# Cross-attention with a gated FFN on one core: K turned by VectorE in blocks of 32 and ordered through DRAM

## What was changed

After the first iteration, VectorE scales K in place in PSUM, turns it there in blocks of 32x32 into the tile that held khat (k_blocks), a DMA writes that to a DRAM scratch of the cell, and four DMAs read it back into kT with the blocks in order. VectorE then multiplies kT by the norm weights in place. TensorE turns K only in the first iteration. The layout of kT changes: the 128 keys of a head lie in four runs of 32, 512 bytes apart from start to start, and the scores read them so. The K and V products wait for the block transpose where they waited for the multiply. The diff, cut:

```diff
         p_blocks = part(GRP)
-        kT = kT_all.rearrange("p (c b h k) -> p c b h k", c=CELLS, h=2, b=NB)
+        kT = kT_all.rearrange("p (c i b h k) -> p c i b h k", c=CELLS, i=4, h=2, b=NB)
+        k_blocks = khat_all
         khat = khat_all.rearrange("p (b h d) -> p b h d", h=2, b=NB)
...
-        def k_turn(it, s):
-            if isinstance(it, int) and it == 0 and 1 <= s <= CELLS:
-                return s - 1, s - 1, k_bank(True, s - 1)
+        def first_turn(it, s):
+            return s - 1 if isinstance(it, int) and it == 0 and 1 <= s <= CELLS else None
+        def k_written(it, s):
             if s > CELLS and not is_last(it):
-                return it * CELLS + (s - 1), s - 5, k_bank(False, s - 5)
+                return it * CELLS + (s - CELLS), s - 5
             if s == 0 and not (isinstance(it, int) and it == 0):
-                return it * CELLS + 3, 3, k_bank(False, 3)
+                return it * CELLS, 3
             return None
-        def k_taken(it, s):
-            if isinstance(it, int) and it == 0 and 1 <= s <= CELLS:
-                return k_turn(it, s)
+        def k_read(it, s):
             if s > CELLS + 1 and not is_last(it):
-                return it * CELLS + (s - 2), s - 6, k_bank(False, s - 6)
+                return it * CELLS + (s - 5), s - 6
             if s < 2 and not (isinstance(it, int) and it == 0):
-                return it * CELLS + 2 + s, 2 + s, k_bank(False, 2 + s)
+                return it * CELLS + (s - 1), 2 + s
+            return None
+        def k_weighted(it, s):
+            if s < CELLS and not (isinstance(it, int) and it == 0):
+                return it * CELLS + (s - 3), s
             return None
...
+            def put_k(turned, cell):
+                sp.wait_ge(k_blk, turned)
+                sp.dma_start(k_dram[cell], k_blocks).then_inc(k_out, 16)
+            def get_k(turned, cell):
+                sp.wait_ge(k_out, turned * 16)
+                for j in range(4):
+                    src = k_dram[cell].rearrange("(i k) (j x) -> j k i x", i=4, j=4)
+                    sp.dma_start(kT_all[j * 32:(j + 1) * 32, cell * 512:(cell + 1) * 512].rearrange("k (i x) -> k i x", i=4),
+                                 src[j]).then_inc(k_in, 16)
+            def counted(of):
+                return of if of is None or isinstance(of[0], int) else (sp.snap(of[0]), of[1])
             def unit_loads(it, s):
+                written, read = counted(k_written(it, s)), counted(k_read(it, s))
                 if since(it, s, 1):
...
                     coming = []
+                if read:
+                    get_k(*read)
                 for where, j in coming[:1]:
                     load_piece(where, j)
+                if written:
+                    put_k(*written)
                 if since(it, s, 2):
...
                 act_e.wait_ge(k_done, n + 1)
+                if not isinstance(n, int) or n > CELLS:
+                    act_e.wait_ge(k_out, n * 16 - CELLS * 16)
                 for b in range(NB):
...
-            def k_turned(n, c, bank):
-                dve.wait_ge(tk_done, n + 1)
-                V.tensor_scalar(kT[:, c, :, :, :].rearrange("p b h k -> p (b h k)"), bank, kw, None, ALU.mult).then_inc(kT_set, 1)
+            def first_turned(c):
+                dve.wait_ge(tk_done, c + 1)
+                V.tensor_scalar(kT_all[:, c * 512:(c + 1) * 512].rearrange("p (i x k) -> p x i k", i=4, x=2 * NB),
+                                k_bank(True, c).rearrange("p (x i k) -> p x i k", x=2 * NB, i=4), kw, None, ALU.mult).then_inc(kT_set, 1)
+            def weigh_k(turned, c):
+                dve.wait_ge(k_in, turned * 64)
+                t = kT_all[:, c * 512:(c + 1) * 512]
+                V.tensor_scalar(t, t, kw, None, ALU.mult).then_inc(kT_set, 1)
...
                 dve.wait_ge(k_pow, n + 1)
-                V.tensor_tensor(khat[:, :, :, :], by_pair(bank),
+                V.tensor_tensor(khat[:, :, :, :] if isinstance(n, int) and n < CELLS else by_pair(bank), by_pair(bank),
                                 ssk[:, 2, :].rearrange("p (b h) -> p b h", h=2).unsqueeze(3).to_broadcast([P, NB, 2, HD]),
                                 ALU.mult).then_inc(k_set, 1)
+            def turn_kb(n, bank):
+                dve.wait_ge(k_set, n + 1)
+                turn_blocks(bank, k_blocks).then_inc(k_blk, 1)
...
                         turn_p(i - 2)
-                    if taken and start and s <= CELLS:
-                        k_turned(*taken)
+                    if first_turn(it, s) is not None:
+                        first_turned(first_turn(it, s))
                     sum_q(i)
...
                         v_low(it, s)
+                    if k_weighted(it, s):
+                        weigh_k(*k_weighted(it, s))
                     if new:
                         scale_k(new[0], new[2])
+                        if not start or s >= CELLS:
+                            turn_kb(new[0], new[2])
                     for step in chain_steps.get((it, s), ()) if isinstance(it, int) else ():
...
-            def turn_k(n, c, bank):
-                pe.wait_ge(k_set, n + 1)
+            def turn_k(c):
+                pe.wait_ge(k_set, c + 1)
+                bank = k_bank(True, c)
                 for k in range(2 * NB):
...
                 for r in range(GRP):
-                    last = mm(ps_s[:, r * HD:(r + 1) * HD], qT[:, r * P:(r + 1) * P], kT[:, c, r // 2, hh, :], start=True, stop=True)
+                    last = mm(ps_s[:, r * HD:(r + 1) * HD], qT[:, r * P:(r + 1) * P], kT[:, c, :, r // 2, hh, :], start=True, stop=True)
                 last.then_inc(s_done, 1)
...
                             pe.wait_ge(vlo_set, it * CELLS + CELLS)
+                        elif start and s == 5:
+                            pe.wait_ge(kT_set, CELLS)
                         else:
-                            pe.wait_ge(kT_set, it * CELLS + (s - 1))
+                            pe.wait_ge(k_blk, it * CELLS + (0 if s == 5 else s - 5))
                         ahead = s >= CELLS and isinstance(it, int) and it % ITS == ITS - 1
...
                             pe.wait_ge(w_lo_set, it * TURNS + 4 - FIRST_LO)
-                            pe.wait_ge(kT_set, it * CELLS + 3)
+                            pe.wait_ge(k_blk, it * CELLS - 1)
                         else:
...
```

More of the change, by code:

```diff
@@ L40, with flamingo_block @@
     ROWS += _n
-def flamingo_block(nc, x, ctx_rows, g_xattn, g_ffn, wq, wk, wv, wo, qnw, knw, gate_w, gate_b, w1, b1, w2, b2, consts, x2_dram, p_dram, q_dram, out):
+def flamingo_block(nc, x, ctx_rows, g_xattn, g_ffn, wq, wk, wv, wo, qnw, knw, gate_w, gate_b, w1, b1, w2, b2, consts, x2_dram, p_dram, q_dram, k_dram, out):
     fp32, f32r, i32 = mybir.dt.float32, mybir.dt.float32r, mybir.dt.int32
@@ L224, in flamingo_block @@
             "q_squared", "q_eps", "q_rsqrt", "qhat_set", "q_blocks_turned", "q_out", "qT_in"))
-        k_sq, k_eps, k_pow, k_set = (sem(n) for n in ("k_squared", "k_eps", "k_rsqrt", "khat_set"))
+        k_sq, k_eps, k_pow, k_set, k_blk, k_out, k_in = (sem(n) for n in ("k_squared", "k_eps", "k_rsqrt", "khat_set", "k_blocks_turned", "k_out", "kT_in"))
         vhi_set, vlo_set, kT_set = (sem(n) for n in ("v_hi_set", "v_lo_set", "kT_set"))
@@ L1288, in iteration @@
                     i = it * UNITS + s
-                    new, taken = k_new(it, s), k_taken(it, s)
+                    new = k_new(it, s)
                     if since(it, s, 2):
                         row_max(i - 2)
-                    if taken and not (start and s <= CELLS):
-                        k_turned(*taken)
                     if since(it, s, 5):
@@ L1626, in iteration @@
                     if is_last(it) and s == 5:
-                        pe.wait_ge(kT_set, it * CELLS + CELLS)
+                        pe.wait_ge(k_blk, it * CELLS)
                     elif is_last(it) and s > 5:
@@ L1639, in iteration @@
                         turn_into(first_bank[0][s + 1], y[:, CELLS + s + 1, :], ctx_t)
-                    if k_turn(it, s):
-                        turn_k(*k_turn(it, s))
+                    if first_turn(it, s) is not None:
+                        turn_k(first_turn(it, s))
                     new = k_new(it, s)
@@ L1820 @@
     args.append(nc.dram_tensor("q_scratch", (2, P, PIECE), mybir.dt.float32, kind="Internal").ap())
+    args.append(nc.dram_tensor("k_scratch", (CELLS, P, PIECE), mybir.dt.float32, kind="Internal").ap())
     args.append(nc.dram_tensor("out", (B, S, D), mybir.dt.float32, kind="ExternalOutput").ap())
```

## What the kernel has to compute

```python
# x: (32, 64, 512), ctx: (32, 64, 512); 32 query heads, 8 KV heads, head size 128
def rms_norm(x, w):
    return x * lax.rsqrt(mean(square(x), axis=-1, keepdims=True) + 1e-6) * w

kv = concatenate([context, latents], axis=1)          # 128 rows for each batch
q = (latents @ Wq).reshape(...).transpose(0, 2, 1, 3)
k = (kv @ Wk).reshape(...).transpose(0, 2, 1, 3)
v = (kv @ Wv).reshape(...).transpose(0, 2, 1, 3)
q, k = rms_norm(q, q_norm_w), rms_norm(k, k_norm_w)
scores = einsum('bhgqd,bhkd->bhgqk', qg, k) / sqrt(128)
out = einsum('bhgqk,bhkd->bhgqd', softmax(scores), v)
x = x + tanh(g_xattn) * (out @ Wo)                    # latents = layernorm(x)
x = x + tanh(g_ffn) * moe_ffn(layernorm(x))           # 3 experts, the best 2 for each batch
```

## Where the time went without the edit

| | |
|---|---|
| median of 3 executions | 1633.59 us (1632.84 to 1634.32) |
| the profiled execution | 1638.42 us, span 1636.6 us, mean granted clock 0.983 |
| TensorE busy, matmuls | 1575.1 us (96%) |
| TensorE weight loads (overlap the matmuls) | 1391.4 us (85%) |
| VectorE, ScalarE, GpSimd busy | 1195.8 (73%), 901.1 (55%), 660.9 us (40%) |
| DMA | 254.56 MB, mean 156 GB/s |
| chain that ended last | TensorE 82%, VectorE 7%, DMA 3% |

### Profiler output for the unedited kernel

How to read it: one execution, slowest core, us unless ns; L and a number is a source line. 1 busy time by engine, 2 the same in 40 slices (tenths; PEclk the granted TensorE clock), 3 DMA queues, 4 the chain that set the end, 5 groups by cost and what they waited for, 6 DMA issues and landing times.

```text
span 1636.6 us, 32348 instructions
## 1 busy us (share of the span) xinstructions
PE 1575.1 (96%) x9420; PEld 1391.4 (85%) x9420; DVE 1195.8 (73%) x2355; ACT 901.1 (55%) x3415; POOL 660.9 (40%) x613
## 2 busy tenths in 40 slices
PE   5899999999999999999999999999999987799998
PEld 5888888888888888888888888888888875688886
DVE  5576676767878787877778777787877775597765
ACT  3554656555555555555555565556565554455443
POOL 4353544444444444544545454444444443300000
PEclk8999999999999999999999999999999998999999
DMA  4455555555565555556555555566555554411111
GB/s 163 146 176 165 175 172 168 172 174 174 174 197 170 173 171 171 173 165 193 190 175 166 179 167 174 165 192 194 165 189 166 165 167 152 142 41 45 45 45 30
DMA packets 260167, 254.56 MB, mean 156 GB/s; under 512 B 30944, under 2 KB 178656, under 8 KB 260064
## 3 DMA queue, kind: packets, MB, share of 16 engines
q1 hardware_dynamic: 240624, 219.12, 44.2%
q10 hardware_dynamic: 19440, 34.15, 5.6%
HBM read 177.08 MB, written 76.09 MB: 155 GB/s over the span
## 4 chain that ended last, share of the span: by engine, by line
PE 82%; DVE 7%; DMA 3%; issue 2%; POOL 2%; SPq 2%; ACT 1%; DVEq 0%; POOLq 0%; ACTq 0%
PE ps_kv L1520 8%; PE ps_kv L1521 8%; PE ps_kv L1522 8%; PE ps_q L1520 7%; PE ps_q L1522 7%; PE ps_q L1521 7%; PE ps_y L1520 7%; PE ps_y L1521 7%; PE ps_y L1522 6%; PE ps_s L1566 6%; PE ps_o L1520 3%; PE ps_o L1521 2%; PE ps_o L1522 2%; PE ps_kv L1540 1%; PE ps_tq L1527 1%
## 5 line engine op out<-in xcount | busy, mean ns | idle before, releaser
L668 POOL TENSOR_TENSOR w_lo<-raw,w_hi 128x512 fp32r<-128x512 f32 x316 | 406.9, 1293 | 246.4 <-ACT w_hi L749 246.2
L1520 PE MATMUL ps_kv<-w_hi,kvt_hi 128*128 128x256 f32 x1032 | 300.6, 291 | 9.2 <-DVE work L1015 9.2
L663 POOL TENSOR_TENSOR ssq<-ssq,half 128x4 f32<-128x4 f32 x128 | 140.7, 1099 | 399.7 <-DVE ssq L989 399.7
L1521 PE MATMUL ps_kv<-w_lo,kvt_hi 128*128 128x256 f32 x1032 | 295.1, 286 | 0.0
L1522 PE MATMUL ps_kv<-w_hi,kvt_lo 128*128 128x256 f32 x1032 | 294.9, 286 | 0.0
L770 ACT ACTIVATE parts<-ps_o 128x512 fp32r<-128x512 f32 x128 | 76.5, 598 | 339.2 <-PE ps_o L1522 331.9
L794 ACT ACTIVATE ps_tp<-ps_s,nmax 128x128 f32<-128x128 f32 x512 | 173.7, 339 | 89.5 <-DVE nmax L1034 89.5
L1520 PE MATMUL ps_y<-w_hi,parts 128*128 128x512 f32 x512 | 207.9, 406 | 10.2 <-DVE parts L1010 5.8
L1520 PEld LDWEIGHTS ps_kv<-w_hi,kvt_hi 128*128 128x128 f32 x1032 | 200.0, 194 | 13.1 <-DVE work L1015 10.2
L1520 PE MATMUL ps_q<-w_hi,kvt_hi 128*128 128x512 f32 x504 | 209.6, 416 | 1.3 <-DVE kvt_lo L985 0.7
L1521 PE MATMUL ps_y<-w_lo,parts 128*128 128x512 f32 x512 | 204.7, 400 | 0.0
(11 more groups left out here) (339 smaller groups left out, 3455.0 us busy)
## 6 DMA issues: line engine op xcount, KB each, us to landing
raw<-in_L_xattn_Wq SPq DMA_DIRECT2D x128, 256.0 KB, 3.1
q_scratch<-work ACTq DMA_DIRECT2D x128, 256.0 KB, 2.4
work<-q_scratch SPq DMA_DIRECT2D x512, 64.0 KB, 2.1
raw<-in_L_xattn_Wo SPq DMA_DIRECT2D x128, 256.0 KB, 3.1
p_scratch<-work SPq DMA_DIRECT2D x128, 256.0 KB, 2.0
work<-p_scratch SPq DMA_DIRECT2D x512, 64.0 KB, 2.2
raw<-in_L_xattn_Wk SPq DMA_DIRECT2D x30, 256.0 KB, 3.1
raw<-in_L_xattn_Wv SPq DMA_DIRECT2D x30, 256.0 KB, 2.9
```

The source lines that it names most:

```text
L663: pow_ = lambda out, a, n: nc.gpsimd.tensor_tensor(out, a, half[:, 0:n], ALU.pow)
L668: nc.gpsimd.tensor_tensor(piece_home(w_lo, it, j), raw_piece(it, j), as_fp32(piece_home(w_hi, it, j)), ALU.subtract).then_inc(w_lo_set, 1)
L1520: mm(out, a_hi_, b_hi_, start=k == 0, stop=False)
L1521: mm(out, a_hi_, b_lo_, start=False, stop=False)
```

## Expected

The prediction took TensorE to bound the kernel where the change acts: 1633.6 us, less 26 us for the transposes removed, plus 1 us for new short waits, gives 1608.6 us, range 1604 to 1617 us.

## On the chip

Slower: a run takes 2.3% more time than it did.

The changed kernel takes 1671.85 us (1668.68 to 1676.14) against 1633.95 us on the same chip: a ratio of 1.023, 95% interval 1.0202 to 1.0258, slower by 38 us. The work that was meant to go is gone: TensorE has 9180 matmul instructions in place of 9420. The profiled execution took 1672.71 us, with a span of 1670.9 us.

The account below looks back on a forecast made before the run.

Parts of the forecast that it names:

- TensorE sets the time, and only less work for it saves time: From 400 to 1300 us: TensorE busy 898.11 of 900 us, so time comes off only if it gets less to do.
- Each cell's four transposes cost TensorE 0.44 us, 26 us in all: TensorE's turn of K in 60 cells after the first iteration: removing it saves about 0.44 us each, 26 us.
- The scores read K in runs of 32 values for free: Scores' matmuls on TensorE: reading K in runs of 32 values was taken to add no time.
- The strongest way to the other side: Scores' moving operand read at half rate: 960 matmuls, about 0.1 us more each, up to 96 us, about 1704 us.
- VectorE's 31 us more are off the path: VectorE's block transposes and multiplies for 60 cells: 31 us more, 1227 of about 1608 us, off the path.
- The bank of a K product comes free no later than before: PSUM bank of a K product: claimed to come free no later than before the change.
- K comes one to three units before its scores, so neither a write nor a read should be waited for; 1 us for new short waits: K's DMA write and reads: K early by one to three units of 10 us, no waits expected, 1 us left.

## Afterwards

### Why the prediction was wrong

The prediction said 1608.6 us, faster by 25 us; measured were 1671.85 us, slower by 38 us. The main cause of the slowdown: K's five transfers in each cell's units go through SyncE's one in-order queue, which also brings weights, Q, P and context rows and had 3.2 us of slack (time in which it waits for engines) in a unit of 10 us. They and the later landing of P's write behind them use it up, and TensorE then waits for data that the change never touched. Of TensorE's 29.3 us of waits in 200 to 1200 us, 17.2 are for such data. Another 11.7 us are for VectorE, about half of them by a second coupling: ScalarE writes its squares of the next K into the tile that K's write to DRAM reads, has to wait for that write, and VectorE waits for the squares. With the squares written elsewhere the waits for VectorE were 5.9 us, but those for transfers 28.6. Leaving the five transfers out, with all the rest of the change (the scores then use the K of the first iteration), gave 1626.16 us. Keeping them and their bytes, but issuing them while the queue waits for P's write anyway, with ScalarE's scratch moved so that K's later write holds nobody up, gave 1626.79 us. Either of these two repairs alone gave no gain: the new order took 1706.68 us (K's write then lands later, and TensorE waits 50 us in 200 to 1200 us for a VectorE that waits for the squares), the moved scratch 1678.43 us. Even with the loss gone the forecast of 1608.6 us would have been missed by 18 us.

**TensorE sets the time, and only less work for it saves time.** True of the kernel before (898.11 of 900 us busy). After the change it was 873.58 of 900.

**Each cell's four transposes cost TensorE 0.44 us, 26 us in all.** Right in kind, a little large. Where no wait intervened (K's transfers left out, or both repairs) an iteration took 81.3 us in place of 82.8: 1.5 us for four cells, 0.38 us each, 23 us in all.

**The scores read K in runs of 32 values for free.** Right within what the traces show. The eight matmul instructions of a unit's scores take 0.81 us up to the start of the next product, before and after. The strongest way to the other side that the prediction named, a halved rate there, didn't happen.

**VectorE's 31 us more are off the path.** Right in the steady iterations, not shown for the rest. VectorE's busy time rose by 1225.3 - 1195.8 = 29.5 us. With its added work in and K's transfers out, the iterations between waits still took 81.3 us each, but the profiled span fell by 12 us (the median by 8), not by 23. Of the rest, 3.3 us are one wait of TensorE for VectorE, which itself had waited 6.5 us for ScalarE, and ScalarE had stood still for a reason that no run shows. The start is 3.4 us longer, as TensorE waits 28.8 us for VectorE in the first 200 us in place of 25.4; whether VectorE's added work does that was not tested. The end is 3.2 us longer, cause open. So even the repaired kernel is only 0.4% faster than before.

**The bank of a K product comes free no later than before.** Right from 200 to 1200 us: none of TensorE's waits there stands before a K or V product.

**K comes one to three units before its scores, so neither a write nor a read should be waited for; 1 us for new short waits.** This is the step that failed: 1 us was left for new waits, and TensorE waited 29.3 us in 200 to 1200 us alone, before 1.9 us. The step asked whether K itself would be late, and TensorE's waits list no K. It didn't ask what the queue would do to the transfers behind K's; a DMA share of 0.56, which the prediction had before it, says nothing about the queue's order. The timeline of SyncE's queue before (start us, us, instruction), one unit:

```profile
833.11 0.36 SPq L465 DMA_DIRECT2D raw<-in_L_xattn_Wq  x1
835.11 0.34 SPq L502 DMA_DIRECT2D p_scratch<-work  x1
837.14 1.76 SPq L510 DMA_DIRECT2D work<-p_scratch  x4
839.08 0.41 SPq L465 DMA_DIRECT2D raw<-in_L_xattn_Wv  x1
```

P's write (L502) waits for VectorE and is issued 2.0 us behind the transfer before it, and P's reads (L510) follow after 2.0 us. The same in the changed kernel, a unit with K (L510 is P's write, L518 its reads, L530 K's write, L536 its reads):

```profile
602.99 0.33 SPq L510 DMA_DIRECT2D p_scratch<-work  x1
606.49 1.76 SPq L518 DMA_DIRECT2D work<-p_scratch  x4
608.52 0.98 SPq L473 DMA_DIRECT2D raw<-in_L_xattn_Wo  x2
609.69 1.75 SPq L526 DMA_DIRECT2D work<-q_scratch  x4
611.57 1.78 SPq L536 DMA_DIRECT2D work<-k_scratch  x4
613.61 0.36 SPq L473 DMA_DIRECT2D raw<-in_L_xattn_Wo  x1
614.08 0.37 SPq L530 DMA_DIRECT2D k_scratch<-work  x1
614.49 0.42 SPq L510 DMA_DIRECT2D p_scratch<-work  x1
617.97 1.77 SPq L518 DMA_DIRECT2D work<-p_scratch  x4
```

From one P write to the next the queue takes 614.49 - 602.99 = 11.5 us, and TensorE's unit is 10.05 us. K's slots are 1.78 + 0.37 us, and P's write, issued 0.4 us behind K's 256 KB, lands after 3.5 us. Together 2.1 + 1.5 = 3.6 us against 3.2 us of slack. Lateness feeds itself: a late queue issues P's write straight behind other transfers in units without K too. Of the 96 writes of P in iterations 1 to 12, the 48 directly behind a write of K landed in a median of 3.4 us and the 48 directly behind a load of weights in 3.6 us; in the kernel before all 96 follow a load of weights, a median of 2.0 us after its issue, and landed in 2.0 us. The next three such intervals took 12.1, 11.0 and 11.3 us, so the four came to 46 us, about 5 more than four of TensorE's units (10.05 to 10.5 us); the context rows of unit 2 and the reads of Q, issued behind them, arrive late. With every transfer for K cut to a sixteenth of its bytes the kernel took 1635.87 us, so 36 of the 46 us go with K's bytes, and some 10 us stay with five transfers that carry few. (In that run ScalarE's wait for K's write is halved too, from 60.9 to 30.8 us, so the split isn't pure.)

The same queue in the kernel with both repairs (L536 and L530 are K's reads and write, L518 P's reads):

```profile
617.57 0.34 SPq L510 DMA_DIRECT2D p_scratch<-work  x1
618.07 1.77 SPq L536 DMA_DIRECT2D work<-k_scratch  x4
619.88 0.43 SPq L530 DMA_DIRECT2D k_scratch<-work  x1
620.49 1.87 SPq L518 DMA_DIRECT2D work<-p_scratch  x4
```

K's slots fall into the wait for P's write, and P's reads start 2.9 us after it. The queue's slack is 2.1 us a unit there, in the changed kernel 0.6 us.

The Trainium skill, page "DMA: Bandwidth & Descriptors", section "Anatomy of one DMA — SWDGE (gpsimd) path", says that DMA engines don't wait on semaphores and that any such wait happens on the issuing sequencer before dispatch. The trace agrees for SyncE's queue: in the changed kernel P's write lands in a median of 3.48 us and its reads start 3.50 us after its issue, and everything behind them waits too, 265.0 us in 200 to 1200 us.

**What a wait costs.** A wait of TensorE costs more than its own length. The same 9180 matmul instructions took 1570.6 us of busy time in the changed kernel and 1553.1 us in the one with both repairs, and the idle time was 100.3 us against 69.0 us. So of 48.8 us between the two profiled spans, 31.3 are idle and 17.5 are longer busy time; after a 3.9 us wait the granted clock averaged 0.60 for 6 us. That all of the 17.5 us is the lower clock was not shown instruction by instruction.

What stays open: how the 36 us that go with K's bytes divide between P's later landing, other late transfers and ScalarE's wait for K's write, and whether K's transfers on another engine's queue would do as well; neither was tried.

### What to carry to other kernels

Count an in-order DMA queue like an engine: its slots of issue plus the waits that block it, against the length of a unit; the slack is the time in which it waits for engines, and new transfers have to fit into it. Where a queue waits for a write to come back, put independent transfers behind that write and ahead of the wait, not ahead of the write. When a buffer gains a DMA as its reader, look for who else writes to it as scratch: here the new order in the queue alone and the moved scratch alone made things worse (1706.68 and 1678.43 us against 1671.85), and both together removed the loss (1626.79 us).

### What the runs showed of the hardware

- The same 256 KB write of P to DRAM landed in a median of 2.0 us in the kernel before, where it is issued 2.0 us behind the transfer ahead of it, and in 3.5 us in the changed kernel, where it is issued about 0.5 us behind one of 256 KB, whether that is a write of K or a load of weights. With K's transfers made small the median was 2.6 us (2.4 us behind K's write of 16 KB, 3.4 us behind a load of weights).
- Four reads of 64 KB issued back to back take SyncE's queue 1.75 to 1.8 us, about 0.44 us each. Four reads of 4 KB in the same places take it 1.7 to 1.8 us too.
- After 3.9 us without work TensorE's granted clock averaged 0.60 for 6 us, and 128x512 matmuls started 0.43 us apart in place of 0.23.
- DMA carried 286.08 MB at a mean of 176 GB/s in the kernel with both repairs, which was as fast as the one without K's 31 MB (1626.79 and 1626.16 us), so a mean of 171 GB/s in the slow kernel was not a limit.
